# Two-layer graph network on one core: edge keys, edge weights, digits and run masks of the first layer done another way

## What was changed

The three operations of the edge keys and the eight of the weights leave POOL. DVE does the weights in step 0 and the keys in four fused operations in steps 1 and 2. The nine digit operations become 27 on a third of the columns each, in steps 4 to 30, and they move from the head of the step to just before the copy of `low_ps`. Each run mask, one two-input f32 operation of 896 columns, becomes seven single-input bf16 operations of 128 columns, with `iota_g` in bf16. The third `near` buffer moves from `src_n` to `spare_n`; the digits are stored at tile 30, not 12.

```diff
-        iota_g = sb("iota_g", [P, P])
+        iota_g = sb("iota_g", [P, P], BF16)
...
-        near = [..., src_n[:, 0:HALF * TW // 2].bitcast(F32)]
+        near = [..., spare_n[:, 0:HALF * TW // 2].bitcast(F32)]
...
         DIGIT_OPS = 9
+        DIGIT_COLS = [k * CBLKS // 3 * P for k in range(4)]
+        DIGIT_ALL = 3 * DIGIT_OPS
         DIGIT_STEP = 4
+        KEY_OPS = 4
+        KEY_COLS = [k * NAT // KEY_OPS for k in range(KEY_OPS + 1)]
...
-                if t == 12:
-                    sp.wait_ge(digit_vec, DIGIT_OPS)
+                if t == 30:
+                    sp.wait_ge(digit_vec, DIGIT_ALL)
                     store_digits()
...
             for k in range(2 * ND):
-                if k == RUNS - 1:
-                    edge_keys()
-                    pool.wait_ge(keys_nat, 1)
-                if k == RUNS:
-                    weights()
                 if k >= RUNS:
                     pool.wait_ge(runs_ps, k - RUNS + 1)
...
-                dve.tensor_tensor(belongs[h], col_keys[:, 1, first:first + HALF].unsqueeze(2).broadcast_to([P, HALF, P]),
-                                  iota_g[:, :].unsqueeze(1).broadcast_to([P, HALF, P]), ALU.is_equal).then_inc(belongs_ready, 1)
+                for j in range(HALF):
+                    ins = dve.tensor_scalar(belongs[h][:, j, :], iota_g[:, :], col_keys[:, 1, first + j:first + j + 1], None,
+                                            ALU.is_equal)
+                ins.then_inc(belongs_ready, 1)
...
+            def weights():
+                dve.wait_ge(L["small"], 16)
+                dve.wait_ge(L["weights"], 80)
+                for e in range(ET):
+                    dve.tensor_scalar(we_s[:, e, :], we_s[:, e, :], mu_b[:, e:e + 1], SCALE, ALU.mult, ALU.mult
+                                      ).then_inc(weights_ready, 1)
+
+            def edge_keys(k):
+                at = slice(KEY_COLS[k], KEY_COLS[k + 1])
                 if k == 0:
+                    dve.wait_ge(L["etype"], 48)
+                dve.scalar_tensor_tensor(key_f[:, at], src_n[:, at], float(ET), et_n[:, at], ALU.mult, ALU.add
+                                         ).then_inc(keys_nat, 1)
+
+            def digit_op(n):
+                dve.wait_ge(*((digit_vec, n) if n else (keys_nat, KEY_OPS)))
+                part, k = divmod(n, DIGIT_OPS)
+                at = slice(DIGIT_COLS[part], DIGIT_COLS[part + 1])
...
             def l0(i, late, early):
-                if DIGIT_STEP <= i < DIGIT_STEP + DIGIT_OPS:
-                    digit_op(i - DIGIT_STEP)
                 if i > 0:
                     join_parts(i - 1, (i - 1) % 2)
...
+                if i == 0:
+                    weights()
+                if 1 <= i <= KEY_OPS // 2:
+                    for k in range(2 * i - 2, 2 * i):
+                        edge_keys(k)
+                if DIGIT_STEP <= i < DIGIT_STEP + DIGIT_ALL:
+                    digit_op(i - DIGIT_STEP)
                 if late:
                     copy_low(late)
                 add_runs(i)
```

More of the change, by code:

```diff
@@ L178, in gnn_kernel @@
         key_idx = src_n[:, :].bitcast(U32)
-        spare_f = spare_n[:, :].bitcast(F32)
-        spare_b = spare_n[:, :].bitcast(BF16)[:, 0:NAT]
+        half_b = src_n[:, :].bitcast(BF16)[:, 0:NAT]
         def parts(tile, at, end):
@@ L208, in gnn_kernel @@
         near_flat = ring_high(2 * HALF * TW // 2)
-        near = [near_flat[:, 0:HALF * TW // 2], near_flat[:, HALF * TW // 2:], src_n[:, 0:HALF * TW // 2].bitcast(F32)]
+        near = [near_flat[:, 0:HALF * TW // 2], near_flat[:, HALF * TW // 2:], spare_n[:, 0:HALF * TW // 2].bitcast(F32)]
         near = [t.bitcast(BF16).rearrange("p (j c) -> p j c", c=TW) for t in near]
@@ L653, in _ @@
                                         ).then_inc(gen_loaded, 16)
[L654 to L667, removed]
             pool.wait_ge(parts_stored, 16 * (TILES // 7))
@@ L933, in _ @@
             late_part(tile(TILES - 1))
-            pe.wait_ge(keys_nat, 1)
+            pe.wait_ge(keys_nat, KEY_OPS)
             pe.wait_ge(picked_ready, ND * GCOLS + 2)
@@ L1446, in copy_low @@
                 dve.tensor_copy(kv_rows[:, 0:4, 0:D], by_type(bank[6])).then_inc(kw_low, 1)
-            def digit_op(k):
-                dve.wait_ge(*((digit_vec, k) if k else (keys_nat, 1)))
-                X, Y, Z = (digits[:, i, :] for i in range(3))
-                if k == 0:
-                    ins = dve.tensor_scalar(spare_n[:, :], dst_n[:, :], 3, 15, ALU.arith_shift_right, ALU.bitwise_and)
+            def weights():
[6 more added lines that the diff above has]
+                at = slice(KEY_COLS[k], KEY_COLS[k + 1])
+                if k == 0:
+                    dve.wait_ge(L["etype"], 48)
[5 more added lines that the diff above has]
+                at = slice(DIGIT_COLS[part], DIGIT_COLS[part + 1])
+                X, Y, Z = (digits[:, i, at] for i in range(3))
+                near_dst, spare_d = dst_n[:, at], src_n[:, at]
+                half = half_b[:, at]
+                if k == 0:
+                    ins = dve.tensor_scalar(spare_d, near_dst, 3, 15, ALU.arith_shift_right, ALU.bitwise_and)
                 elif k == 1:
-                    ins = dve.tensor_scalar(X, spare_n[:, :], -2.0, 16.0, ALU.mult, ALU.add)
+                    ins = dve.tensor_scalar(X, spare_d, -2.0, 16.0, ALU.mult, ALU.add)
                 elif k == 2:
-                    ins = dve.tensor_scalar(spare_n[:, :], dst_n[:, :], 7, None, ALU.bitwise_and)
+                    ins = dve.tensor_scalar(spare_d, near_dst, 7, None, ALU.bitwise_and)
                 elif k == 3:
-                    ins = dve.tensor_scalar(Y, spare_n[:, :], -2.0, 8.0, ALU.mult, ALU.add)
+                    ins = dve.tensor_scalar(Y, spare_d, -2.0, 8.0, ALU.mult, ALU.add)
                 elif k == 4:
@@ L1462, in digit_op @@
                 elif k == 5:
-                    ins = dve.scalar_tensor_tensor(spare_b, Y, 0.25, Y, ALU.mult, ALU.mult)
+                    ins = dve.scalar_tensor_tensor(half, Y, 0.25, Y, ALU.mult, ALU.mult)
                 elif k == 7:
-                    ins = dve.tensor_scalar(spare_b, dst_n[:, :], 0.0, FAR_PLACE, ALU.is_lt, ALU.mult)
+                    ins = dve.tensor_scalar(half, near_dst, 0.0, FAR_PLACE, ALU.is_lt, ALU.mult)
                 else:
-                    ins = dve.tensor_tensor(Z, Z, spare_b, ALU.add)
+                    ins = dve.tensor_tensor(Z, Z, half, ALU.add)
                 ins.then_inc(digit_vec, 1)
             def l0(i, late, early):
-                if DIGIT_STEP <= i < DIGIT_STEP + DIGIT_OPS:
-                    digit_op(i - DIGIT_STEP)
                 if i > 0:
```

## The computation

```python
# x [6250,128] f32; src, dst [200000] int32, dst sorted; edge_type in 0..7; node_type in 0..3
def L0(x, W, b, src, dst):
    neigh_sum = segment_sum(x[src], dst, N)
    deg = segment_sum(ones, dst, N)
    mean = where(deg > 0, neigh_sum / max(deg, 1), x)
    return relu(concatenate([x, mean]) @ W.T + b)

def L1(x, src, dst, edge_type, node_type, W_Q, W_K, W_V, W_edge, mu):
    Q, K, V = (type_matmul(x, W, node_type) for W in (W_Q, W_K, W_V))
    k_t = type_matmul(K[src], W_edge, edge_type)
    scores = sum(Q[dst] * k_t, -1) / sqrt(128) * mu[edge_type]
    attn = sparse_softmax(scores, dst)
    return segment_sum(V[src] * attn, dst, N)

x = layernorm(x + L0(x, ...))
x = layernorm(x + L1(x, ...))
```

## Baseline

| | |
|---|---|
| median of the timed runs | 3025.26 us |
| profiled execution: own time; span | 3026.45 us; 3024.6 us |
| first layer, from POOL's first gather of the sweep to the last L816 of the tail | 58.5 us to about 1014 us |
| POOL over the span | 74% busy |
| 600 to 750 us: PE, DVE, ACT, POOL busy | 146.7, 129.8, 90.3, 115.0 us; PEclk 1.00 |
| 0 to 150 us: PE, DVE, ACT, POOL busy | 74.4, 117.6, 72.3, 110.1 us; PEclk 0.86 |
| 50 to 200 us: PE waits for gathered rows (L769 from DMA `ring`, `src_n`) | 6.5 + 8.1 us |
| 150 to 900 us: DVE waits for PE L828 before the copy of L1446 | 70.5 us in 40 waits |
| 150 to 900 us: POOL waits for PE L769 | 1.8 us in 6 waits |
| the chain of waits, starts of `more_belongs` L1381 after the digits | 461.00, 479.37, 497.73 us |
| 50 to 180 us: L658, eight scalings on POOL | 3.0 us busy, 0.7 us idle before |
| DVE digit operations on 1664 columns | six or seven of 0.94 to 1.02 us, two (L1461, L1463) of 1.88 us |

### Its profile

How to read it: one execution, slowest core, us unless ns; L and a number is a source line. 1 busy time by engine, 2 the same in 40 slices (tenths; PEclk the granted TensorE clock), 3 DMA queues, 4 the chain that set the end, 5 groups by cost and what they waited for, 6 DMA issues and landing times.

```text
span 3024.6 us, 38410 instructions
## 1 busy us (share of the span) xinstructions
PE 2381.9 (79%) x13802; PEld 1834.5 (61%) x13802; DVE 1535.3 (51%) x4730; ACT 1165.0 (39%) x2057; POOL 2230.0 (74%) x2302
## 2 busy tenths in 40 slices
PE   2799999999999577777777777777777777777777
PEld 1566777777777355555655565556656565656555
DVE  8788888888888323333333333333333333333334
ACT  5455566656655222323223232323233232323233
POOL 6877777777777277777777777777777777777774
PEclk8999999999999788888888888888888888888888
DMA  7255555555555343444434443444444443444432
GB/s 182 65 154 151 163 165 159 156 156 159 166 157 159 116 118 113 117 116 117 116 116 116 117 116 113 117 117 117 116 115 116 117 116 114 116 117 116 117 115 72
DMA packets 256816, 384.03 MB, mean 127 GB/s; under 512 B 100624, under 2 KB 188987, under 8 KB 250353
## 3 DMA queue, kind: packets, MB, share of 16 engines
q0 software_dynamic: 108112, 273.13, 32.3%
q1 hardware_dynamic: 146689, 107.53, 11.5%
q10 hardware_dynamic: 1824, 0.92, 0.1%
HBM read 304.30 MB, written 77.13 MB: 126 GB/s over the span
## 4 chain that ended last, share of the span: by engine, by line
POOL 51%; issue 18%; PE 17%; DVE 11%; ACT 1%; DMA 1%; SPq 0%; POOLq 0%; DVEq 0%
POOL ring L686 49%; PE banks L743 6%; PE banks L769 3%; PE banks L735 2%; POOL ring L681 2%; DVE more_belongs L1381 2%; PE banks L816 1%; PE banks L821 1%; DVE sums L1349 1%; PE banks L828 1%; DVE sums L1350 1%; DVE run_sums L1392 1%; POOL src_n L681 1%; PE banks L758 1%; DVE ring L1396 0%
## 5 line engine op out<-in xcount | busy, mean ns | idle before, releaser
L686 POOL DMA_INDIRECT ring<-kv_table,src_n x1563 | 1478.7, 946 | 476.1 <-issue 476.1
L971 PE MATMUL banks<-identf,ring 128*128 128x128 f32 x1568 | 294.0, 350 | 492.9 <-DMA ring<-kv_table,src_n 492.9
L1629 DVE COPY sums<-banks 128x512 f32<-128x512 f32 x392 | 260.5, 689 | 726.5 <-PE banks L987 724.8
L743 PE MATMUL banks<-sums,picks 128*126 128x385 bf16 x2401 | 578.7, 329 | 28.3 <-ACT picks L1104 20.3
L681 POOL DMA_INDIRECT ring<-x_part_rows,work x462 | 470.4, 1018 | 142.7 <-issue 138.7
L1104 ACT ACTIVATE picks<-banks 128x343 bf16<-128x343 f32 x882 | 437.9, 512 | 325.1 <-PE banks L735 281.2
L971 PEld LDWEIGHTS banks<-identf,ring 128*128 128x128 f32 x1568 | 242.9, 183 | 515.6 <-DMA ring<-kv_table,src_n 515.6
L1186 ACT ACTIVATE work<-banks,negmax 128x2048 f32<-128x2048 f32 x98 | 192.8, 1968 | 787.2 <-DVE negmax L1575 787.2
L1194 ACT ACTIVATE work<-banks 128x512 f32<-128x512 f32 x392 | 223.3, 596 | 579.5 <-PE banks L971 566.4
L1572 DVE TENSOR_REDUCE largest<-banks 128x1 f32<-128x2048 f32 x98 | 224.6, 2292 | 354.6 <-PE banks L958 354.6
L743 PEld LDWEIGHTS banks<-sums,picks 128*126 128x126 bf16 x2401 | 315.2, 136 | 143.0 <-ACT picks L1104 37.9
(11 more groups left out here) (260 smaller groups left out, 2255.2 us busy)
## 6 DMA issues: line engine op xcount, KB each, us to landing
kv_table<-ring SPq DMA_DIRECT2D x49, 1024.0 KB, 4.3
ring<-kv_table,src_n POOLq DMA_INDIRECT x1563
sums<-x_typed SPq DMA_DIRECT2D x99, 128.0 KB, 2.8
x_typed<-work SPq DMA_DIRECT2D x49, 256.0 KB, 2.8
ring<-x_part_rows,work POOLq DMA_INDIRECT x462
x_part_rows<-sums SPq DMA_DIRECT2D x7, 675.5 KB, 6.8
src_n<-x_part_rows,work POOLq DMA_INDIRECT x224
sums<-x_rows SPq DMA_DIRECT2D x51, 64.0 KB, 3.0
```

The costliest lines, as they stand in the source:

```text
L686: pool.indirect_dma_start(kv_ring[u][:, j, :], None, table, bass.IndirectOffsetOnAxis(ap=of, axis=0)).then_inc(l1_rows[2 * u + j // RUN], 16)
L743: mm = pe.matmul(bank[2 + i % 2][0:SLOTS, 0:3 * D + 1], picked[:, i % 2, h, 0:SLOTS], x_parts[:, h, 0:3 * D + 1], start=(h == 0), stop=(h ...
L971: tr = pe.transpose(bank[KEY_BANK[g]][:, j * P:(j + 1) * P], kv_ring[k.u][:, g * 4 + j, 0:D], identf[:, :])
L1629: dve.tensor_copy(prob[:, g * 4:(g + 1) * 4, :].rearrange("p a b -> p (a b)"), bank[PROB_BANK[g]]).then_inc(prob_copied, 1)
```

## Measured

New time over old: 1.0039, so close to no change.

The change makes the kernel slower by 0.4%: 3036.81 us median (3033.76 to 3038.02, 8 runs) against 3024.86 us (3022.51 to 3025.73, 8 runs); ratio 1.0039, 95% interval 1.0028 to 1.005. The forecast was 3011 us. The profiled execution took 3035.96 us, its span is 3034.2 us.

What follows compares the result with a forecast made beforehand. The prediction took POOL's unbroken gathers as the first layer's limit, with the TensorE and DVE loop close by; POOL's 14 us came off and the second layer stayed: 3025 - 14 = 3011 us, range 3000 to 3022.

Steps and rivals of the forecast that it cites:

- The second layer is unchanged.: Second layer, whose code the change leaves alone: claimed to keep its time, so no term for it in the sum.
- perhaps 0.1 us a step: First layer, DVE's run masks: seven comparisons take 1.1 us against 1.0 to 1.1 before, costing DVE 5 us in all.
- TensorE and DVE could thus gain 20 us, but POOL has only its 14 us to give.: First layer: TensorE and DVE could gain 20 us, but POOL gives only 14 and becomes the limit for nearly the whole sweep.
- 14.6 + 10.8 us: First layer, TensorE and DVE: 14.6 us of TensorE's waiting for gathered rows, plus the digits' cost of about 10.8 us.
- POOL's 1.31 us a gather: First layer: POOL never rests, each gather with its issue gap takes 1.31 us, so 14 a step take 18.3 us.
- Taking the work from POOL, 14 us.: First layer: three key operations (10.2 us) and eight scalings (3.7 us) leave POOL, on the path, together 14 us.
- The digits, about 10.8 us.: First layer, DVE: split digit operations fall into its wait for L828, 1.8 us a step, so about 10.8 us disappears.
- The strongest rival: First layer: 14 extra comparisons slow POOL's gathers by 0.4 us or more a step, about 3031 us; slower overall given 0.08.

## Afterwards

### Why the prediction was wrong

**The step that failed: "The second layer is unchanged."** Its code is, its time is not. The gathers of the second layer took 16.8 us more, and the run masks (next paragraph) cost 17.7 us in the first: these two turned a gain of 25.1 us into a loss, and the first of them the prediction put at nothing. The change took from POOL all its tensor-scalar instructions, and without one in POOL's program every gather takes 957 ns instead of 946. The second layer is one row of 1563 gathers on POOL, each followed by 0.30 us of issue, so it became 16.8 us longer. With one tensor-scalar multiply on a single element a partition added to POOL, and nothing else, the changed kernel took 3018.3 us instead of 3036.8, faster than the kernel before (ratio 0.9984), and its gathers 946 ns; with three equally small copies instead it took 3036.6 us and 957 ns. Where the multiply stands, before the gathers or among them, made no difference when it was tried in a group of three (3019.7 and 3020.6 us). Why a kind of instruction changes the time of another is not shown. The Trainium skill (GPSIMD Engine Reference, section on instruction dispatch) says that each of the engine's cores finds the routine for an instruction's opcode in a table in software; a table that is laid out by the kinds a program has would fit, and no run here shows it.

**The run masks: "perhaps 0.1 us a step", 5 us in all.** This term was mis-sized: with the masks alone put back in the changed kernel the first layer ended 17.7 us earlier (1003.0 instead of 1020.7 us) and the kernel took 3020.2 us; with the masks alone changed in the kernel before, the first layer ended 16.2 us later and it took 3045.0 us (ratio 1.0064). The comparison itself was read correctly, 0.16 us from start to start, but seven of them take 1.14 us against 1.01, and this comes twice in the stretch that decides the step, not once: 0.26 us. Beside that, the nine one-hot comparisons of 344 columns in this stretch take 2.29 us instead of 2.13 from about tile 17 on, when more of them meet a gather, and its other operations take 0.14 us more. The step rose from 18.37 to 18.9 us. Before tile 0, where POOL's gathers decide, the masks alone changed in the kernel before gained 4.4 us; in the changed kernel they gained only 0.8 us there (138.2 to 137.4 us).

**"TensorE and DVE could thus gain 20 us, but POOL has only its 14 us to give."** The second half is wrong. With the masks as before and the rest changed, the first layer ended 25.1 us earlier, not 14; the prediction's own terms for TensorE and DVE without the masks, 14.6 + 10.8 us, come to 25.4. POOL's 1.31 us a gather was taken as its own pace, and it held gathers in it that DVE had held up: 1.59 us instead of 0.95, once in most steps. An undisturbed gather takes 0.95 + 0.30 us, so 14 of them 17.5 us and not 18.3. The hold gives way when POOL comes later: with the masks as before and the rest changed, most held gathers took 1.34 us. In the changed kernel POOL even waits for TensorE, 34.8 us between 460 and 940 us.

**Taking the work from POOL, 14 us.** Right in size: with the masks as before, the copy for tile 0 comes 15.2 us earlier (153.4 to 138.2 us). With the masks changed it is 11.4 us, the amount that came back with the work alone put back on POOL; the gains of the two overlap, and together they are 16.0 us.

**The digits, about 10.8 us.** Right: from the copy of tile 0 to that of tile 12 it is 222.4 us with the masks as before, against 232.0 us, a gain of 9.6 us. Cut in thirds and placed ahead of a wait for TensorE they are nearly free: with a third of a digit operation in it the step was 18.4 us with the masks as before, the same as in the kernel before without any.

**The strongest rival**, that the 14 extra comparisons a step slow POOL's gathers and bring the time to about 3031 us, named the right part and the wrong victim. POOL's gathers fell from 1018 to 977 ns on average in the first layer; it is DVE that pays. Its time was nearer to the measured one by luck, for it had neither the step's growth on DVE nor the second layer.

The sum as measured, at the last copy of the first layer: -25.1 us from POOL's work and the digits, +17.7 us from the masks, and +16.8 us in the second layer, +9.4 us in all. By stages: -16.0 us to tile 0, -7.5 us to tile 12, +16.1 us from there to tile 48, +16.8 us in the second layer.

The Trainium skill (SBUF — State Buffer, who interferes with whom) says that a DVE instruction with two SBUF inputs contends with a GpSimd instruction that reads SBUF, and adds, as an inference, that descriptor generation is not touched by it. By the first half the trace agrees: in the kernel before, 50 of the 62 gathers that began during a two-input mask operation took over 1.3 us. The 1.59 us gather that begins 0.32 us after the start of such an operation speaks against the second, unless what waits in it is the read of its row numbers from SBUF; no run tells the two apart.

### What to carry to other kernels

When a change takes the last instruction of some kind from an engine that issues thousands of the same DMA, compare the minimum and the median duration of that DMA between the two traces before looking anywhere else: 11 ns a piece was here, 1563 times, more than the first layer's net gain of 7.4 us. Read a saturated engine's pace from its undisturbed instructions, and ask of each long one who held it; the time that another engine took from it is not part of its pace. And count an operation on the deciding stretch as often as it stands there, from first start to the next operation's start.

### What the runs showed of the hardware that was not expected

- An indirect DMA on POOL takes 946 or 957 ns by whether POOL's program has a tensor-scalar instruction: a minimum of 942 ns in the second layer of the six kernels with one (or nine), of 952 ns in the four without. It holds for the whole run and is the same for 1563 gathers. What in the program does it is open beyond the kind of instruction.
- A two-input f32 operation of 1.09 us on DVE holds up a gather on POOL that begins during it until the operation is over: in the kernel before and in the one with the masks put back, of 97 such gathers that took over 1.3 us, 93 ended 0.81 to 0.83 us after it, so that one beginning 0.32 us into it takes 1.59 us instead of 0.95 and one beginning 0.58 us into it 1.34. Four that began less than 0.05 us into it were not held (0.95 us).
- It goes the other way too: of the bf16 comparisons of 344 columns on DVE, all 114 that took over 0.35 us from 460 to 900 us in the changed kernel (0.36 to 0.49 us instead of 0.30) had begun 0.5 to 0.7 us after the start of a gather.
- A 128-column bf16 comparison with one SBUF input takes 0.16 us from start to start and one of 344 columns 0.22 us: 216 more columns cost 0.06 us, so by an estimate from these two about 0.12 us of either goes with the instruction and not with its columns. Seven of 128 columns take 1.14 us, one two-input f32 operation of 896 columns 1.01.
